# Splitting the second expert weights of a routed decoder layer: subtractions on one engine, another load order, the bias a step ahead

## The edit

- All eight subtractions are VectorE's. Expert 0's comes in the iteration of sequence 2, expert 1's behind the last table of the first routing, 2, 3 and 7 around the last attention output, 4 to 6 at the third tile.
- ScalarE makes the high parts of 1, 2 and 3 at other places, and that of 7 ahead of 4, 5 and 6.
- W2 is loaded in the order 0, 1, 2, 3, 7, 4, 5, 6, with 3 and 7 issued earlier. The table that tells the first tiles how many splits to wait for asks for all eight where the expert is 4 or higher.
- In each expert tile, VectorE copies the bias column one step ahead, and the cast that makes the high part of the hidden values goes from VectorE to ScalarE.
- In the unrolled tiles, the expert's number is read into a register once per engine and tile.

```diff
+SPLIT_ORDER = (0, 1, 2, 3, 7, 4, 5, 6)
...
@@ attention @@
-    if placing and name in ("scalar", "gpsimd"):
-        split_expert(core, name, eng, 1)
...
-    if placing and name in ("scalar", "gpsimd"):
-        split_expert(core, name, eng, 2)
...
         routing_index(core, eng, 0)
+        split_expert(core, name, eng, 1)
+    if placing and name == "scalar":
+        split_expert(core, name, eng, 2)
...
-    if it.v == 2 and name in ("scalar", "gpsimd"):
-        split_expert(core, name, eng, 0)
+    if name in ("scalar", "vector"):
+        if it.v == 2:
+            split_expert(core, name, eng, 0)
+        elif name == "scalar" and choosing:
+            split_expert(core, name, eng, 1)
+        elif name == "scalar" and placing:
+            split_expert(core, name, eng, 3)
@@ experts_sync, experts_rest_sync @@
-    for x in range(EARLY, POOL_SPLITS):
+    for x in (1, 2):
         load_expert(core, e, x)
     memory_over(core, e)
...
+    load_expert(core, e, 3)
...
+    core.e["t_tile"].wait(e, LAST_BATCH)
+    load_expert(core, e, 7)
     core.e["p_hT"].wait(e, LAST_BATCH)
-    for x in range(POOL_SPLITS, NE - 1):
+    for x in (4, 5, 6):
         load_expert(core, e, x)
@@ split_expert @@
+    n = SPLIT_ORDER.index(x)
     hi, lo = expert_part(core, x, 0), expert_part(core, x, 1)
     if name == "scalar":
-        loaded(core, eng, x)
+        loaded(core, eng, n)
         eng.activation(hi, lo.bitcast(F32), ACT.Copy).then_inc(core.w2["hi"], 1)
-        return
...
+    elif name == "vector":
+        eng.wait_ge(core.w2["hi"], n + 1)
+        eng.tensor_tensor(lo, lo.bitcast(F32), hi.bitcast(F32), ALU.subtract).then_inc(core.w2["lo"], 1)
@@ experts @@
-        if n == 2:
-            load_expert(core, eng, NE - 1)
...
     elif name == "scalar":
-        if n == 4:
-            split_expert(core, name, eng, 7)
         at(1, ex_rows_t)
         if n == 1:
-            split_expert(core, name, eng, 3)
+            split_expert(core, name, eng, 7)
...
     elif name == "vector":
-        if n == 1:
+        at(1, ex_bias)
+        if n == 0:
+            split_expert(core, name, eng, 2)
+        elif n == 1:
             st_output(core, name, eng, LAST_BATCH, it)
             st_moments(core, name, eng, LAST_BATCH, it, 2)
+            split_expert(core, name, eng, 3)
             st_normalise(core, name, eng, LAST_BATCH, it, 2)
-        elif n == 2:
-            eng.wait_ge(core.w2["lo_pool"], POOL_SPLITS)
-            split_expert(core, name, eng, 3)
+            split_expert(core, name, eng, 7)
...
         if n == 3:
             split_expert(core, name, eng, 6)
-            split_expert(core, name, eng, 7)
@@ ex_bias, ex_hidden @@
+def ex_bias(core, name, eng, b):
+    x = expert_of(core, eng, b)
+    core.m["h"].wait(eng, b.back(2))
+    core.m["b1t"].at(eng.tensor_copy(core.b1_tile[b.p][:, :], core.b1_cols[:, bass.ds(x * FT, FT)]))
...
             core.m["h"].at(act)
+            if half == 0:
+                core.m["out"].wait(eng, b.back(2))
+            core.m["h"].wait(eng, b, half)
+            part = slice(half * half_tiles, (half + 1) * half_tiles)
+            core.m["hid_hi"].at(eng.activation(core.hid_hi[b.p][:, part, :], core.hid[:, part, :], ACT.Copy))
     elif name == "vector":
-        x = expert_of(core, eng, b)
-        core.m["h"].wait(eng, b.back(2))
-        core.m["b1t"].at(eng.tensor_copy(core.b1_tile[b.p][:, :], core.b1_cols[:, bass.ds(x * FT, FT)]))
-        core.m["out"].wait(eng, b.back(2))
-        for half in range(2):
-            part = slice(half * half_tiles, (half + 1) * half_tiles)
-            core.m["h"].wait(eng, b, half)
-            core.m["hid_hi"].at(eng.tensor_copy(core.hid_hi[b.p][:, part, :], core.hid[:, part, :]))
         core.m["hid_hi"].wait(eng, b)
```

More of the change, by code:

```diff
@@ L48 @@
 EARLY = 1
-POOL_SPLITS = 3
+SPLIT_ORDER = (0, 1, 2, 3, 7, 4, 5, 6)
 QROWS = 2 * 3 * HD
@@ L169, in __init__ @@
         self.linked = 0
+        self.known = {}
         self.xn_dram = nc.dram_tensor("xn_rows", (NB * S, D), F32).ap()
@@ L471, in make_events @@
     core.w2_in = [sem(core, f"w2_in{i}") for i in range(2)]
-    core.w2 = {n: sem(core, "w2_" + n) for n in "hi lo lo_pool".split()}
+    core.w2 = {n: sem(core, "w2_" + n) for n in "hi lo".split()}
     core.w1_in = dma_event(core, "w1_in")
@@ L1431, in experts_rest_sync, with loaded @@
     ex_load(core, "sync", e, Step(0, 1))
+    core.e["t_tile"].wait(e, LAST_BATCH)
+    load_expert(core, e, 7)
     core.e["p_hT"].wait(e, LAST_BATCH)
-    for x in range(POOL_SPLITS, NE - 1):
+    for x in (4, 5, 6):
         load_expert(core, e, x)
 def load_expert(core, eng, x):
-    if x >= 2:
-        loaded(core, eng, x - 2)
+    n = SPLIT_ORDER.index(x)
+    if n >= 2:
+        loaded(core, eng, n - 2)
     loads(core, eng, expert_part(core, x, 1).bitcast(F32).rearrange("p (k n) -> p k n", k=FT),
-          core.t["L0_ffn_W2"][x].rearrange("(k p) n -> p k n", p=P), core.w2_in[x % 2])
-def loaded(core, eng, x):
-    eng.wait_ge(core.w2_in[x % 2], 16 * (x // 2 + 1))
+          core.t["L0_ffn_W2"][x].rearrange("(k p) n -> p k n", p=P), core.w2_in[n % 2])
+def loaded(core, eng, n):
+    eng.wait_ge(core.w2_in[n % 2], 16 * (n // 2 + 1))
 def expert_part(core, x, part):
@@ L1701, in tile_tables @@
     link(core, e.tensor_copy(core.tile_expert[:, first:first + n], core.expert_f[:, 0:n]))
-    link(core, e.tensor_scalar(core.loads_f[:, 0:n], core.expert_f[:, 0:n], -1.0, float(NE), ALU.mult, ALU.add))
+    link(core, e.scalar_tensor_tensor(out=core.loads_f[:, 0:n], in0=core.expert_f[:, 0:n], scalar=float(NE // 2),
+                                      in1=core.expert_f[:, 0:n], op0=ALU.is_ge, op1=ALU.mult))
     settle(core, e)
+    link(core, e.tensor_scalar(core.loads_f[:, 0:n], core.loads_f[:, 0:n], -1.0, float(NE), ALU.mult, ALU.add))
     link(core, e.tensor_copy(core.tile_col[:, first:first + n], core.col_f[:, 0:n]))
+    settle(core, e)
     e.tensor_copy(core.tile_splits[:, first:first + n], core.loads_f[:, 0:n]).then_inc(core.r["order"], 1)
@@ L1916, in expert_of, with tile_number @@
 def expert_of(core, eng, b):
+    if isinstance(b.v, int) and (eng, b.v) in core.known:
+        return core.known[eng, b.v]
+    x = tile_number(core, eng, b)
+    if isinstance(b.v, int):
+        core.known[eng, b.v] = x
+    return x
+def tile_number(core, eng, b):
     return eng.value_load(core.tile_expert[0:1, bass.ds(b.v, 1)], min_val=0, max_val=NE - 1)
```

## The program it belongs to

```python
x = x + attn(layernorm(x))                  # exp(-dist), then softmax
x = x + xattn(ctx, ctx, layernorm(x), mask) # 16 heads
xs = layernorm(x).reshape(-1, 256)          # 2048 tokens
weights, sel = top_k(xs @ Wg, 2); weights = softmax(weights)
h = relu(einsum('td,edf->etf', xs, W1) + b1[:, None, :])     # 8 experts, 256 -> 1024
out_e = einsum('etf,efd->etd', h, W2) + b2[:, None, :]       # 1024 -> 256
out = einsum('tk,tkd->td', weights, out_e[sel, tok[:, None]])
x = x + out.reshape(x.shape)
```

## The kernel as it stood

| what | value |
|---|---|
| time, median of 3 | 673.43 us (672.36 to 675.08) |
| profiled execution, time and span | 675.28 us, 672.3 us |
| TensorE busy | 604.3 us (90%) |
| VectorE busy | 407.6 us (61%) |
| ScalarE busy | 281.2 us (42%) |
| GpSimd busy | 213.3 us (32%) |
| mean granted TensorE clock | 0.949 |
| chain that ended last | TensorE 67%, VectorE 12%, DMA 8%, issue 4%, ScalarE 4% |

### Profiler output for the unedited kernel

One profiled execution on the slowest core, in us unless ns is written; L12 is line 12 of the kernel. 1 busy time (PEld: TensorE's weight loads), 2 busy tenths in 40 slices (PEclk: granted clock), 3 DMA queues, 4 the chain that ended last, 5 costly groups with the idle time before them and its releaser, 6 DMA issues.

```text
span 672.3 us, 15234 instructions
## 1 busy us (share of the span) xinstructions
PE 604.3 (90%) x4857; PEld 556.9 (83%) x4900; DVE 407.6 (61%) x994; ACT 281.2 (42%) x701; POOL 213.3 (32%) x262
## 2 busy tenths in 40 slices
PE   4766999999999999989858868999799999999992
PEld 4765888888898988877746868999799999999992
DVE  3536857777686767666894666676444444444441
ACT  4332374745545473625162732232343433344340
POOL 8311120512112020101062213432464545555531
PEclk9889999999999999998887978899799999999996
DMA  7382909080633619091256935365667676776741
GB/s 213 94 101 85 102 11 100 3 136 10 77 68 49 96 21 122 4 120 40 62 163 224 368 120 159 94 210 160 165 169 220 174 219 176 215 185 206 202 115 20
DMA packets 55430, 85.34 MB, mean 127 GB/s; under 512 B 6416, under 2 KB 44144, under 8 KB 55376
## 3 DMA queue, kind: packets, MB, share of 16 engines
q1 hardware_dynamic: 46368, 73.59, 45.3%
q0 software_dynamic: 7616, 10.26, 8.7%
q10 hardware_dynamic: 1392, 0.79, 0.4%
HBM read 62.44 MB, written 9.31 MB: 107 GB/s over the span
## 4 chain that ended last, share of the span: by engine, by line
PE 67%; DVE 12%; DMA 8%; issue 4%; ACT 4%; SPq 2%; DVEq 2%; POOL 1%; POOLq 0%
PE bank L1997 15%; PE bank L977 13%; PE bank L2041 13%; PE bank L1217 5%; PE bank L1274 4%; PE bank L1303 4%; DMA experts_w<-L_ffn_W 4%; PE bank L1271 3%; PE bank L1214 3%; DMA q_stack<-cq_lo 2%; ACT hid L2007 2%; PE bank L943 2%; DVE xn_ffn L896 1%; DMA exp_ring<-L_attn_Wo 1%; PE bank L1113 1%
## 5 line engine op out<-in xcount | busy, mean ns | idle before, releaser
L1997 PE MATMUL bank<-slots_t,w_now 128*128 128x128 f32 x1248 | 150.0, 280 | 3.1 <-DMA w_now<-L_ffn_W 3.1
L1997 PEld LDWEIGHTS bank<-slots_t,w_now 128*128 128x128 f32 x1248 | 146.8, 197 | 3.3 <-DMA w_now<-L_ffn_W 3.3
L2007 ACT ACTIVATE hid<-bank,b_tile 128x128 f32<-128x128 f32 x312 | 85.7, 376 | 124.1 <-DVE b_tile L2013 100.3
L1956 POOL DMA_INDIRECT out<-y,scatter_now x39 | 63.0, 1615 | 133.1 <-DVE y L2055 125.9
L1225 DVE TENSOR_REDUCE row_max<-bank 128x2 f32<-128x512 f32 x128 | 81.1, 683 | 13.0 <-PE bank L1217 13.0
L2041 PE MATMUL bank<-experts_w,hid_hi 128*128 x624 | 85.8, 291 | 0.5 <-issue 0.5
L1286 ACT ACTIVATE exp_ring<-bank 128x512 f32<-128x512 f32 x128 | 68.2, 608 | 36.8 <-PE bank L1274 36.8
L2018 DVE CAST hid_hi<-hid 128x512 fp32r<-128x512 f32 x78 | 33.6, 431 | 77.7 <-ACT hid L2007 59.7
L2041 PEld LDWEIGHTS bank<-experts_w,hid_hi 128*128 128x128 f32 x624 | 78.7, 194 | 0.6 <-issue 0.6
L1217 PE MATMUL bank<-k_stack,q_stack 96*128 96x256 f32 x256 | 68.0, 380 | 4.3 <-DMA q_stack<-cq_lo 4.3
L1274 PE MATMUL bank<-q_stack,k_stack 98*128 98x256 f32 x256 | 68.5, 388 | 0.0
(11 more groups left out here) (270 smaller groups left out, 1051.7 us busy)
## 6 DMA issues: line engine op xcount, KB each, us to landing
w_now<-L_ffn_W SPq DMA_DIRECT2D x39, 1024.0 KB
experts_w<-L_ffn_W SPq DMA_DIRECT2D x8, 1024.0 KB
k_stack<-ck_hi SPq DMA_DIRECT2D x32, 128.0 KB, 4.7
q_stack<-cq_hi SPq DMA_DIRECT2D x32, 128.0 KB, 6.7
ctx_in<-ctx SPq DMA_DIRECT2D x8, 256.0 KB, 7.7
k_stack<-ck_lo SPq DMA_DIRECT2D x16, 128.0 KB, 4.9
q_stack<-cq_lo SPq DMA_DIRECT2D x16, 128.0 KB, 8.1
out<-x SPq DMA_DIRECT2D x7, 256.0 KB, 7.7
```

Of the source, the lines that this page charges most:

```text
L1956: core.rows_out.at(eng.indirect_dma_start(core.out_rows, bass.IndirectOffsetOnAxis(ap=core.scatter_now[b.p][:, :], axis=0), core.y[b.p][:, ...
L1997: mm = eng.matmul(banks[half][:, f * P:(f + 1) * P], core.w1_now[b.p][:, c, start:start + P], core.slots_t[b.p][:, c, :], start=c == 0, st ...
L2007: act = eng.activation(core.hid[:, g, :], banks[half][:, f * P:(f + 1) * P], ACT.Relu, bias=core.b1_tile[b.p][:, g:g + 1])
```

## Forecast, written ahead of the run

Three stretches were taken to matter: TensorE's waits before the experts and at their start, and VectorE's work in their early body. 673.4 - 9 - 5 - 2 + 1 = 658.4 us, range 652 to 666 us.

## Timing with the edit

New time over old: 0.9722, so faster.

The changed kernel takes 654.84 us (median of 4 runs, 654.35 to 655.43) where the kernel before took 673.52 us beside it: ratio 0.9722, 95% interval 0.970 to 0.9743, so 18.7 us less. The profiled execution spans 653.7 us (before: 672.3 us), with a mean granted clock of 0.963 (before: 0.949). TensorE's busy time is nearly the same, 598.1 us after 604.3 us.

A forecast was written before the change was run, and what follows sets the result against it.

The forecast's parts named there:

- The stretch before the experts: Before the last attention work ends: without GpSimd's W2 subtractions beside VectorE's normalise, 8 us less, plus 1 us for slow matmuls.
- The start of the experts: First expert tiles: W1 comes sooner and VectorE reaches the routing work about 5 us earlier; 5 us taken off.
- The body of the experts: Expert tiles from 400 to 420 us: fewer register reads and casts on VectorE may give 2 us; later tiles gain nothing.
- The losses: Expert 0's subtraction and the longer ScalarE steps cost about 1 us.
- The way to the other side: ScalarE waits at early copies of experts 1 and 3 for loads; attention stalls over 15 us, about 678 us; slower 0.03.

## Afterwards

### Why the prediction was right

The main cause of the 18.7 us is that TensorE no longer stands still for VectorE. Three parts of the change do this, and the largest is the smallest piece of work: the copy of the bias column, 0.17 us on VectorE, made one step ahead. Of two changed kernels with the casts on VectorE, the one with the copy a step ahead took 653.90 us and the one with the copy in the tile's own step 665.95 us (663.18 to 668.26), about 12 us more. GpSimd's subtractions put back cost 6.2 us, the old load order and split places 8.6 us, and bias and casts together 11.1 us. These three sum to 25.9 us, more than the whole gain, because the parts depend on each other: bias, casts and expert numbers changed alone in the kernel before gained only 3.8 us.

- **The time.** 658.4 us was forecast, with a range of 652 to 666 us; 654.84 us was measured. The sum was 3.6 us short in its gain. One step of it was wrong in its reason and 4 us too small, the step ahead of the experts was some 2 us too large, and 1 us of losses was not found; that these partly cancel is luck.
- **The stretch before the experts: right in place and reason, 2 us too large.** It was said that two GpSimd subtractions side by side with VectorE's normalise stretch it to 9.20 us, and that 9 us would come back. The normalise took 0.73 us in the changed kernel, and the first tile came 8.3 us earlier; 1.4 us of this was won before, by a higher granted clock in that execution (1.00 instead of 0.83 from 302 to 312 us, after equal waits), so 6.8 us are left. With the subtractions of experts 1 and 2 back on GpSimd, the kernel took 661.08 us and the first tile was 6.4 us later. The lengths fit a stall of whole instructions: two subtractions lasted 9.16 us and the normalise beside them 9.20 us, and with the pair 2 us earlier, other VectorE instructions stood still (5.86 instead of 1.55 us, 4.94 instead of 0.73 us). The Trainium skill, page SBUF — State Buffer, section "Who interferes with whom", tells of a port pair that both engines share and only one can hold. VectorE operations with two inputs in SBUF contend for it with GpSimd instructions that read SBUF, and so do VectorE's one-input forms that use two ports, of which it says: "Whoever issues first gets the shared pair for the whole instruction". By that rule, both the table's multiplications and the normalise can stand still beside such a subtraction, and the traces agree.
- **The start of the experts: right in size, half right in reason.** It was said that earlier loads and earlier subtractions of experts 3 and 7 would bring both the fourth tile's W1 and VectorE's routing forward, for 5 us. From tile 4 to tile 5 the changed kernel won 5.3 us, and 0.9 us was lost again over the first tiles. With the old order and places back, the kernel took 663.43 us, the stretch took 18.3 instead of 14.1 us, and TensorE waited 7.26 us for VectorE's routing, but only 0.36 us for W1. So VectorE's queue is the cause that the run shows, and W1 is not, once GpSimd's work is gone and the bias is early. The new order alone was not enough either: with bias and casts late, that stretch took 17.2 us, and 12.1 us with only the casts on VectorE, so the early bias has its share here too, which the prediction did not have. Bias, casts and expert numbers changed alone did not shorten it at all (20.8 us, before 19.4).
- **The body of the experts: the step that failed.** The prediction took 2 us there, in the tiles with the second routing, for "fewer register reads and casts on VectorE". The stretch (tiles 6 to 8) gave 6.1 us, and not by these. With the casts put back on VectorE the kernel took 653.90 us, no more than with them on ScalarE. With casts and bias both put back it took 665.95 us, and tiles 6 to 8 took 22.0 us (before 22.9, changed kernel 16.8), although expert numbers were still read only once; so the bias copy a step ahead gives the gain. The page of the kernel before has the row that hints at it: ScalarE's activations idle for 100.3 us in all until a bias column came, in the routing tiles 5 to 8 us each. There, ScalarE and VectorE worked one after the other, and TensorE waited 2.5 us for a routing table behind them and then ran at a lower clock. With the column ready a step ahead they work side by side, and TensorE is full. The idle time of ScalarE by itself is no price: in the steady tiles with bias and casts late, ScalarE idles for the column too, and each tile takes 6.62 us as in the changed kernel.
- **The losses.** 1 us was set for expert 0's subtraction on VectorE and longer ScalarE steps. None of it is seen: the transposes behind expert 0's subtraction start at 149.04 us in the changed kernel and at 149.06 us before, and steady tiles take 6.62 us in both. The 0.9 us lost between tiles 1 and 4 is there with the casts back on VectorE too (13.8 us in both, 13.0 before), so it is not ScalarE's longer steps.
- **The way to the other side.** It was said that ScalarE might wait at its early copies for loads that memory holds back. It did, 6.41 us ahead of expert 1's copy at 335.80 us, but TensorE waited only 1.69 us by it. The 678 us given for this way were not worked out from any row.

What stays open: whether the earlier loads or the earlier subtractions carry the 8.6 us of the second part, as they were not tried apart, and whether its share at tile 2 (2.8 us in the trace, a longer wait for gathered rows and a lower clock behind it) belongs to them at all. Expert numbers read once per tile were kept in every kernel that undid a part, so their share was not measured by itself either; with bias and casts late, tiles 6 to 8 were only 0.9 us shorter than before.

### What to carry to other kernels

When an engine idles before a group, look at how small the work is that it waited for. A copy of 0.17 us that stood in a queue behind several us of other work kept ScalarE idle for 5.57 and 8.13 us, and TensorE lost 6.1 us over these tiles. Such a copy is moved ahead without adding any work, while taking other work off the same engine may bring nothing. Then look whether TensorE waits behind it: where it does not, the same idle time costs nothing. Moving work to another engine is only safe once its inputs are early: with the casts on ScalarE and the bias late, the kernel took 30.9 us more than the changed one. Don't run long GpSimd operations on SBUF beside VectorE work that is on the path, and don't add up the prices of parts undone one at a time: they came to 25.9 us for a gain of 18.7 us.

### What the runs showed of the hardware beyond that

- Which VectorE instructions stand still depends on when GpSimd starts. The same two GpSimd subtractions stalled only the normalise in the kernel before; in the kernel where they start 2 us earlier they stalled the table's multiplications first and then the normalise. VectorE lost about 8.5 us in both.
- After a pause of TensorE the granted clock can be lower for a while: from 380 to 400 us it was 0.74 in the kernel before (TensorE busy 11.75 of 20 us) and 0.91 in the changed one (17.30 of 20 us). One product of 32 matmuls took 5.47 us there and 3.74 us at full clock. So a removed wait can give back more than its own length.
- It is not lower after every pause. TensorE waits 3.1 to 4.1 us for the gathered rows of tile 14 in every kernel. Behind that wait, in the changed kernel and then with GpSimd's subtractions back:

```profile
456.68 0.69 PE L1983 MATMUL bank<-ident,slots_in 128*128 128x128 f32 x2 [3.31 <-DMA slots_in<-xn_rows,gather_now]
457.16 6.32 PE L2019 MATMUL bank<-slots_t,w_now 128*128 128x128 f32 x32
...
463.35 0.44 PE L1985 MATMUL bank<-ident,slots_in 128*128 128x128 f32 x2 [3.20 <-DMA slots_in<-xn_rows,gather_now]
463.62 3.74 PE L2021 MATMUL bank<-slots_t,w_now 128*128 128x128 f32 x32
```

The granted clock in the 7 us behind the wait was 0.58 in the first, mostly the lower of the two levels (1.2 GHz), and 1.00 in the second (2.4 GHz), and from tile 14's start to tile 15's it took 9.5 and 6.7 us. With only the casts put back the wait was 3.20 us as well, and the same product took 5.36 us. No edit touches that tile. So a difference of 2 to 3 us between the traces of two single executions can be the clock's alone, and the medians of several runs are the better measure.
